# A gated linear attention block and a routed MLP: another order of VectorE's work in the middle periods, an earlier last key sum, two record buffers

## The diff under test

VectorE's multiplies by keys come as calls of their own (`pair`) and no longer inside each odd scan; the calls of the periods are listed anew, with period 0 apart. The split of the normalized input (`attn_split`) goes to the end of the period before, ahead of the last MLP product. The head scale goes ahead of the routing statistics. On GpSimd the columns 9 and 13 of later units wait for the next pair of key multiplies as those of unit 0 do, and the records of the last period are written beside columns 4 to 11 in place of 0 to 7. Record and address have two buffers. TensorE's last key sum goes ahead of the last down product, its first one ahead of a transposition, and some fillers are moved or dropped. ScalarE prepares the gates and the first normalization ahead of the routing's normalization.

```diff
-        where = s1("where", [P, 2, TT], I32)
-        record = s1("record", [P, 2, TT, 4], I32)
+        where = s1("where", [P, 2, 2, TT], I32)
+        record = s1("record", [P, 2, 2, TT, 4], I32)
...
@@ -535,7 +535,7 @@
 
                 n = HD * b + d
                 pool.wait_ge(state_ready, n + 1)
-                if b == 0 and d < HD - 2:
+                if d < HD - 2 and (b == 0 or d in (9, 13)):
                     pool.wait_ge(kv_ready, n - d % 2 + 4)
                 if d == 0:
                     pool.wait_ge(q_ready, b + 1)
@@ -551,19 +551,22 @@
                     pool.wait_ge(record_ready, b + 1)
                     pool.wait_ge(filled, 16)
                 nc.gpsimd.indirect_dma_start(
-                    out=table_dram, out_offset=bass.IndirectOffsetOnAxis(ap=where[:, k, t:t + 1], axis=0),
-                    in_=record[:, k, t, :], in_offset=None).then_inc(recorded, 16)
-                if j == 2 * UNITS[b] - 1 and b + 1 < U:
-                    pool.wait_ge(recorded, 16 * 2 * T0[b + 1])
-                    pool.sem_inc(record_free, 1)
-
-            pool.sem_inc(record_free, 1)
+                    out=table_dram, out_offset=bass.IndirectOffsetOnAxis(ap=where[:, b % 2, k, t:t + 1], axis=0),
+                    in_=record[:, b % 2, k, t, :], in_offset=None).then_inc(recorded, 16)
+
+            def give_record(written):
+                pool.wait_ge(recorded, 16 * 2 * T0[written])
+                pool.sem_inc(record_free, 1)
+
             for p in range(U):
                 for d in range(HD):
                     query(p, d)
-                    if p >= 3 and d < 2 * UNITS[p - 3]:
-                        write_record(p - 3, d)
+                    if p >= 3 and 4 <= d < 4 + 2 * UNITS[p - 3]:
+                        write_record(p - 3, d - 4)
+            give_record(1)
             for b in range(U - 3, U):
+                if b == U - 1:
+                    give_record(U - 1)
                 for j in range(2 * UNITS[b]):
                     write_record(b, j)
                     if b == U - 1:
@@ -756,7 +759,7 @@
             def mlp_turn(b):
                 if b > 0:
                     pe.wait_ge(x3T_ready, KB * b)
-                keep_busy(up_ps[0][:], 5)
+                keep_busy(up_ps[0][:], 3)
                 for kb in range(KB):
                     if b > 0:
                         pe.wait_ge(logits_read, b)
@@ -862,10 +865,10 @@
                     keys(coming)
                 if head >= 0:
                     out_proj(head)
+                if p < U:
+                    sum_keys(p, 0)
                 if routed >= 0:
                     x3_turn(routed)
-                if p < U:
-                    sum_keys(p, 0)
                 if coming < U:
                     values(coming, 0)
                 if routed >= 0:
@@ -890,10 +893,12 @@
                         sum_keys(p, 2)
                     elif f == 4 and p + 2 < U:
                         zn_turn(p + 2)
+                    elif f == MB and p < U:
+                        keep_busy(up_ps[1][:], 3)
+                        sum_keys(p, 3)
+                        keep_busy(up_ps[1][:], 3)
                     elif f == MB + 1 and p < U:
-                        keep_busy(up_ps[0][:], 5)
-                        sum_keys(p, 3)
-                        keep_busy(up_ps[0][:], 3)
+                        keep_busy(up_ps[0][:], 2)
                         head_var(p)
             pe.wait_ge(hT_used, MB * U)
             keep_busy(ring[0][:], 6)
@@ -1177,15 +1182,13 @@
                     head_norm(head)
                 if coming < U:
                     queries(coming)
+                    gate_abs(coming)
+                    gate_soft(coming)
+                if head >= 0:
+                    first_norm(head)
                 if routed >= 0:
                     route_norm(routed)
-                if coming < U:
-                    gate_abs(coming)
-                    gate_soft(coming)
-                if routed >= 0:
                     route_x3(routed)
-                if head >= 0:
-                    first_norm(head)
                 if coming < U:
                     keys(coming)
                 if p + 2 < U:
@@ -1346,10 +1349,6 @@
                     initial = state(b - 1, d)[:, WIDTH[b - 1] - 1:WIDTH[b - 1]]
                 V.tensor_tensor_scan(state(b, d), decay_ps[:, 0:w], kv[n % 4][:, 0:w], initial, ALU.mult,
                                      ALU.add).then_inc(state_ready, 1)
-                if d % 2 == 1 and d + 1 < HD:
-                    key_value(b, d + 1)
-                    key_value(b, d + 2)
-
             def head_gate(b, m):
                 dve.wait_ge(silu_ready, 2 * b + m + 1)
                 dve.wait_ge(o_squared, 2 * b + m + 1)
@@ place @@
-                dve.wait_ge(record_free, b + 1)
+                late(dve, record_free, b - 1)
...
-                V.tensor_copy(where[:, :, 0:n], pos[:, :, 0:n]).then_inc(record_ready, 1)
+                V.tensor_copy(where[:, b % 2, :, 0:n], pos[:, :, 0:n]).then_inc(record_ready, 1)
...
@@ -1539,85 +1538,106 @@
             for p in range(U + 1):
                 head, coming, routed = p - 1, p + 1, p - 2
 
+                def step(*columns):
                     if p < U:
+                        for d in columns:
+                            scan(p, d)
+
+                def pair(d):
+                    if p < U:
+                        key_value(p, d)
+                        key_value(p, d + 1)
+
                 if p == 0:
+                    pair(0)
+                    step(0)
                     second_start()
+                    step(1)
+                    pair(2)
+                    step(2, 3)
+                    pair(4)
                     attn_split(1)
+                    attn_stats(2)
+                    step(4, 5)
+                    pair(6)
+                    step(6)
+                    decay_log(1)
+                    mean_square(2)
+                    scales(2)
+                    step(7)
+                    pair(8)
+                    step(8, 9)
+                    pair(10)
+                    step(10)
+                    for i, (raw, w) in enumerate([(raw_1, w1), (raw_3, w3)]):
+                        dve.wait_ge(w_mlp_hi, i + 1)
+                        low_part(w, raw[:], w_mlp)
+                    head_gate(0, 0)
+                    step(11)
+                    pair(12)
+                    step(12, 13)
+                    pair(14)
+                    step(14, 15)
+                    attn_split(2)
+                    continue
+
+                pair(0)
+                step(0, 1)
+                pair(2)
+                step(2)
+                head_gate(head, 1)
                 if routed >= 0:
                     residual(routed)
+                head_scale(head)
+                step(3)
+                if routed >= 0:
                     route_stats(routed)
                 if p + 2 < U:
                     attn_stats(p + 2)
                 if routed >= 0:
                     route_shift(routed)
                 if coming < U:
                     decay_log(coming)
                 if p + 2 < U:
                     mean_square(p + 2)
+                first_sum(head)
+                pair(4)
+                step(4, 5)
                 if p + 2 < U:
                     scales(p + 2)
                 if routed >= 0:
                     choose(routed)
+                mlp_split(head)
+                pair(6)
+                step(6, 7)
+                mlp(head, 0)
+                pair(8)
+                step(8)
+                mlp(head, 1)
+                step(9)
+                pair(10)
+                if routed >= 0:
+                    numbers(routed)
+                step(10)
+                mlp(head, 2)
+                if p < U:
+                    head_gate(p, 0)
+                step(11)
+                if routed >= 0:
+                    place(routed)
+                pair(12)
+                mlp(head, 3)
+                if p == U:
+                    expert_low(ew1, raw_e1, ew1_hi, 0, ew1_split)
+                step(12, 13)
+                pair(14)
+                mlp(head, 4)
+                step(14, 15)
+                if p + 2 < U:
+                    attn_split(p + 2)
+                mlp(head, 5)
+                if p == U:
+                    expert_low(ew2, raw_e2, ew2_hi, 0, ew2_split)
             residual(U - 1)
             route_stats(U - 1)
             route_shift(U - 1)
```

More of the change, by code:

```diff
@@ L1470, in place @@
                 V.tensor_tensor(taken[:], taken[:], taken_t[:], ALU.add).then_inc(route_chain, 1)
-                dve.wait_ge(record_free, b + 1)
+                late(dve, record_free, b - 1)
                 for k in range(2):
-                    V.tensor_copy(record[:, k, 0:n, 0:2],
+                    V.tensor_copy(record[:, b % 2, k, 0:n, 0:2],
```

(23 more changed lines are left out.)

## What the kernel has to compute

```python
x = L0_attn_x                                   # (4, 512, 256)
x = x + attn(_layernorm(x))                     # below
x = x + moe(_layernorm(x))

def attn(x):                                    # 16 heads, 8 key and 16 value columns per head
    xn = rmsnorm(x, ln1_w)
    q, k, v = xn @ Wq, xn @ Wk * scaling, xn @ Wv
    gk = log_sigmoid(xn @ Wkg1 @ Wkg2 + bkg2) / 16
    g = xn @ Wg + bg
    def step(S, inp):                           # along the 512 tokens
        qt, kt, vt, gt = inp
        S = S * exp(gt)[..., None] + kt[..., None] * vt[..., None, :]
        return S, einsum('bhk,bhkd->bhd', qt, S)
    o = normalized_per_head(scan(step)) * silu(g)
    x = x + o @ Wo
    xn2 = rmsnorm(x, ln2_w)
    return x + silu(xn2 @ W1) * (xn2 @ W3) @ W2  # 704 hidden columns

def moe(x):                                     # F = 1024
    top_val, top_idx = top_k(x @ gate_w + gate_b, 2)
    comb = softmax(top_val) * alpha[top_idx]
    return sum_e comb_e * (gelu(x @ fc1_w[e] + fc1_b[e]) @ fc2_w[e] + fc2_b[e])
```

## The kernel as it stood

| | us |
|---|---|
| median of three runs | 611.45 |
| profiled execution | 606.5 |
| its span | 604.8 |
| TensorE matmuls busy | 520.8 (86%) |
| VectorE busy | 368.7 (61%) |
| ScalarE busy | 288.2 (48%) |
| GpSimd busy | 279.0 (46%) |
| 64 scans | 76.7, 1208 ns each |
| 64 key multiplies | 65.6, 1063 ns each |
| 64 query multiplies on GpSimd | 90.2, 1417 ns each |
| routing statistics of one unit | 1.41 and 0.38 |

### Its profile

The page is one execution under the profiler, slowest core; times in us unless marked ns, Lnnn a source line. Parts: engine busy times, 40 slices in busy tenths (PEclk is TensorE's granted clock), DMA queues, the critical chain, the costliest instruction groups (busy, mean ns, idle before and its releaser), DMA issues.

```text
span 604.8 us, 9700 instructions
## 1 busy us (share of the span) xinstructions
PE 520.8 (86%) x3234; PEld 416.4 (69%) x3234; DVE 368.7 (61%) x671; ACT 288.2 (48%) x526; POOL 279.0 (46%) x248
## 2 busy tenths in 40 slices
PE   8589889998899777988975899999999978898980
PEld 3454357765575555656831599999999978798980
DVE  3699997698789869451541354336535476466351
ACT  4565366238412731175320464538545677476350
POOL 2044633342345554440605523555653576668544
PEclk9889898999898868998985899999999999899996
DMA  7693323224322410050062332334432266435231
GB/s 231 183 282 105 105 70 106 69 71 139 105 71 69 139 37 0 1 184 26 1 203 80 99 134 35 43 53 115 100 52 44 40 179 207 130 107 114 41 48 12
DMA packets 41092, 57.92 MB, mean 96 GB/s; under 512 B 6917, under 2 KB 27418, under 8 KB 40922
## 3 DMA queue, kind: packets, MB, share of 16 engines
q1 hardware_dynamic: 31770, 47.07, 24.5%
q0 software_dynamic: 9280, 10.31, 9.9%
HBM read 46.41 MB, written 12.26 MB: 97 GB/s over the span
## 4 chain that ended last, share of the span: by engine, by line
PE 31%; issue 11%; DMA 6%; POOL 4%; DVE 3%; ACT 1%; DVEq 0%; POOLq 0%; ACTq 0%
DMA out_dram<-y_out,row_out 5%; PE up_ps L367 3%; PE up_ps L368 2%; PE up_ps L369 2%; PE ring L625 2%; PE ring L367 2%; PE ring L369 2%; PE ring L368 2%; PE res_ps L369 2%; PE res_ps L368 2%; PE res_ps L367 2%; POOL routing_table L553 2%; PE mix_ps L369 2%; PE mix_ps L367 2%; PE mix_ps L368 2%
## 5 line engine op out<-in xcount | busy, mean ns | idle before, releaser
L545 POOL TENSOR_TENSOR qs<-state_all,q_sb 128x512 f32<-128x512 f32 x64 | 90.2, 1417 | 149.6 <-DVE state_all L1347 103.7
L592 POOL DMA_INDIRECT out_dram<-y_out,row_out x42 | 84.7, 2016 | 74.3 <-DVE y_out L1693 61.5
L1347 DVE TENSOR_TENSOR_SCAN state_all<-mix_ps,kv 128x512 f32<-128x512 f32 x64 | 76.7, 1208 | 0.1
L1256 ACT CAST hidT<-hid 128x1024 fp32r<-128x1024 f32 x42 | 42.1, 1052 | 68.2 <-PE res_ps L369 62.7
L1333 DVE TENSOR_TENSOR kv<-vrep,k_sb 128x512 f32<-128x512 f32 x64 | 65.6, 1063 | 4.2 <-DMA vrep<-v_rows 4.2
L579 POOL DMA_INDIRECT landing<-normed_rows,row_in x46 | 48.0, 1043 | 24.5 <-POOL row_in L576 16.2
L553 POOL DMA_INDIRECT routing_table<-record,where x32 | 36.2, 1131 | 47.0 <-DVE where L1489 39.1
L1678 DVE TENSOR_TENSOR hidT<-hid,hidT 128x1024 fp32r<-128x1024 f32 x42 | 49.6, 1221 | 12.7 <-ACT hidT L1256 12.7
L367 PE MATMUL up_ps<-xT,ew 128*128 128x256 f32 x168 | 47.8, 284 | 8.7 <-DVE xT L1664 7.1
L367 PE MATMUL ring<-ew,hidT 128*128 128x256 f32 x168 | 50.1, 298 | 2.7 <-DVE hidT L1678 2.7
L368 PE MATMUL ring<-ew,hidT 128*128 128x256 f32 x168 | 48.1, 287 | 0.0
(11 more groups left out here) (237 smaller groups left out, 1383.8 us busy)
## 6 DMA issues: line engine op xcount, KB each, us to landing
vrep<-v_rows SPq DMA_DIRECT2D x64, 256.0 KB, 3.4
raw_e<-in_L_ffn_fc_w_dram SPq DMA_DIRECT2D x16, 1024.0 KB, 5.7
xin<-in_L_attn_x_dram SPq DMA_DIRECT2D x4, 512.0 KB, 5.6
v_rows<-vT SPq DMA_DIRECT2D x8, 256.0 KB, 2.1
out_dram<-x SPq DMA_DIRECT2D x4, 512.0 KB, 3.0
normed_rows<-x SPq DMA_DIRECT2D x4, 512.0 KB, 3.4
b_bc<-in_L_ffn_fc_b_dram SPq DMA_DIRECT2D x1, 1024.0 KB, 6.0
landing<-normed_rows,row_in POOLq DMA_INDIRECT x46, 3.5
```

The source lines that it names most:

```text
L545: nc.gpsimd.tensor_tensor(qs[d % QS][:, 0:w], state(b, d), q_sb[b % 2][:, 0:w], ALU.mult).then_inc(qs_ready, 1)
L592: nc.gpsimd.indirect_dma_start(out=out_rows, out_offset=bass.IndirectOffsetOnAxis(ap=row_out[:, h:h + 1], axis=0), in_=y_out[:, h, :], in_ ...
L1256: nc.scalar.copy(hidT[0][:, fs, :], hid[:, fs, :]).then_inc(hid_hi, 1)
L1347: V.tensor_tensor_scan(state(b, d), decay_ps[:, 0:w], kv[n % 4][:, 0:w], initial, ALU.mult, ALU.add).then_inc(state_ready, 1)
```

## On the chip

New time over old: 0.9572, so faster.

The changed kernel takes 586.08 us (median of four runs, 584.34 to 587.56), the kernel before 612.86 us in the four runs beside it. The ratio is 0.9572 with a 95% interval of 0.951 to 0.9634, so 4.3% faster. The forecast of 606.5 us with a range from 598 to 614 us is missed on the fast side.

The account below looks back on a forecast made before the run. The prediction held that no engine bounds the middle periods alone; a loop of waits sets the period. Its gains, less the later statistics, summed to some 5 us, giving 606.5 us, range 598 to 614.

Parts of the forecast that it names:

- Some 5 us: Whole kernel: about 1 us in the first full period, 1.5 to 2 in each of the next two, under 1 last.
- the 4.55 us ahead of the first product: VectorE's idle wait before the first MLP product: last columns' pair of multiplies and two scans were to move into it.
- the later products coming at TensorE's pace: Later MLP products: filling the wait before the first product was to let them keep TensorE's pace; no separate size given.
- The output projection starts about 1.7 us earlier: Head gate to head scale: routing statistics leave these 3.6 us, so the output projection may start about 1.7 us earlier.
- Two fillers fewer ahead of the MLP transposes: TensorE before the MLP transposes: two fillers fewer are worth 0.8 us, as five take 1.98 us on the chain.
- The multiplies meet GpSimd's work less: VectorE's key multiplies: GpSimd waiting at two columns a period saves up to 2 us of VectorE's time in each of three periods.
- The later routing statistics come straight back: Routing periods: statistics come about 2.5 us later and VectorE already waits for logits, so head gate to MLP split hardly shrinks.
- In the last period it does come back: Last period: the forecast counted a gain of under 1 us there, with the later routing statistics eating into gains.
- The last key sum ahead of one down product counts nothing: TensorE's last key sum, moved ahead of one down product: removes no wait that could be seen, so counted as nothing.
- The expert phase is untouched: Expert phase: claimed to be unaffected by the change, with no gain or loss counted.
- the second record buffer and the later scatters: Record writing: both were said to remove no visible wait and were counted as nothing.

## Afterwards

### Why the prediction was wrong

**The main cause is the order of VectorE's list among the MLP products.** That stretch of the list alone, put into the kernel before, took it from 610.5 to 588.60 us: 21.9 us, where the whole change brings 26.8 us (612.86 to 586.08). All the rest of the change adds 2.5 us to it (588.60 to 586.08), and the intervals of these two kernels overlap. With that stretch alone put back to the old order the changed kernel took 599.15 us, 13 us more. The two runs do not move quite the same: the first also takes the multiplies for columns 6 and 7 from ahead of the MLP split to behind it, the second leaves them behind it. In the first run this goes with 4.6 us less from first residual sum to split.

TensorE's clock is not what tells these kernels apart. Over the three middle periods 0.97 was granted with the stretch put back to old, where they took 164.5 us, and 0.96 in the changed kernel, where they took 155.2 us.

What the stretch does: VectorE works through a fixed list, and in the kernel before scans stood behind waits that had nothing to do with them. Scan 11 stood behind the routing arithmetic, so TensorE waited 3.05 us for its column in the third middle period. Scan 13 and the multiplies for columns 14 and 15 stood behind the fifth product, which itself waited 5.03 us for TensorE. The last scan and the split for the next unit stood behind the last product. In the new list the second scan of a pair fills the wait ahead of the first product, scan 11 goes ahead of the routing, and scans and split go ahead of the products that wait. TensorE is then busy through the whole stretch (24.80 of 24.80 us in the second middle period, and 22.90 of 22.90 in the third), and first to last product takes 73.30 us over three periods in place of 84.35; 9.9 of the 11.05 us lie in the second and third. Which of these moves within the stretch brings how much was not taken apart.

Point by point:

- *"Some 5 us" in all.* The trace has 25.7 us in three full periods, less 1.4 us before the first head gate, 2.2 us in the last period and 2.0 us in the routing of the last unit: 20.1 us. The step that failed is this sum: the filling of VectorE's waits was named for one place, the 4.55 us ahead of the first product, and the later products coming at TensorE's pace got no term of their own. What moves into that place is also less than was said: the multiplies for columns 6 and 7 and scan 7, as scan 6 stood there already. The waits of 3.70 and 5.03 us ahead of the fifth product and of 3.05 us on TensorE at the key sum were not looked for. That later products would come at TensorE's pace was right; its size was missed: it measured 11.05 us in the stretch itself, and last product to next head gate fell by another 3.7 us.
- *The output projection starts about 1.7 us earlier, as the routing statistics leave the time between head gate and head scale.* That time fell from 3.64 to 1.78 us in the second middle period and from 3.64 to 2.71 us in the third, where the head scale then waited 0.85 us for ScalarE.
- *Two fillers fewer ahead of the MLP transposes are worth 0.8 us.* In the chain of the last period below three take 1.29 us, where five took 1.98 us. The effect on the time was not run alone.
- *The multiplies meet GpSimd's work less, "up to 2 us" a period from GpSimd's two waits.* The meeting is real, and its saving was larger: 65.6 us fell to 50.7 us for all multiplies. With the two waits out of the changed kernel they cost 59.1 us, so 6.5 us come by the rest of the change and 8.4 us by the waits, where up to 6 us were forecast. But that kernel took 584.45 us, no longer than with the waits. So this term gains nothing measurable in the new order. In the old one it counts: with GpSimd waiting at each odd column, the kernel before took 600.35 us, 9.4 us less. The Trainium skill (SBUF — State Buffer, "Who interferes with whom") says that a VectorE instruction with two inputs in SBUF contends with a GpSimd instruction that reads SBUF. The trace agrees: a pair took 2.33 us beside GpSimd's multiplies and 1.26 us apart from them, and the scans, which read one input from PSUM, took 1.21 us throughout.
- *The later routing statistics come straight back, so head gate to MLP split hardly shrinks in the periods that route.* Wrong in the middle periods: from head gate to split the time fell from 39.0 to 33.8 us over the two that route, and from 16.4 to 12.9 us in the first. Three parts of it were not counted. The multiplies for columns 6 and 7 no longer stand between the logits and the split; with the MLP stretch alone new, that interval fell from 5.49 and 5.48 us to 3.22 us each. The first residual sum goes ahead of a scan and a pair of multiplies; put back there, the kernel took 589.01 us, 3 us more (the intervals overlap), of which the trace shows nearly all in the one period without routing. And ScalarE normalizes for that sum ahead of its wait for the statistics. With ScalarE's and TensorE's lists old the kernel took 596.42 us, ScalarE stood 3.81 us for the statistics, and VectorE's first sum waited 2.27 us for ScalarE. So where VectorE's list put the statistics later, ScalarE's list had to follow. With all of VectorE's and GpSimd's lists new and ScalarE's and TensorE's old the time is 7.8 us above that with the MLP stretch alone new (596.42 and 588.60): the rest of VectorE's and GpSimd's new lists costs time as long as the other two lists are old. ScalarE's share of this was not run apart from TensorE's.
- *In the last period it does come back.* This is the chain of waits of the changed kernel there:

```profile
233.01 1.92 PE res_ps L800 x8
...
237.23 0.70 ACT head_rstd L1075
...
238.61 1.29 DVE ogT L1364 x2
239.90 1.33 DVE stats L1408 x4
...
246.10 3.39 PE up_ps L818 x16
249.49 1.29 PE up_ps L628 x3
```

The head scale waits for the squares, which stand behind the last down product (L800, 1.92 us). The statistics follow the head scale, and the logits' 16 small matmuls (L818) took 3.39 us where the kernel before had 1.95 us. What differs in that row is TensorE's clock: 0.54 was granted there, and 1.00 in the kernel before. The logits of the last unit, behind this period, took 3.58 us at 0.50 and 1.95 us at 1.00. With only GpSimd's two waits taken out of the changed kernel, and TensorE's list as it is, these two rows took 2.22 and 1.95 us, so this part of the loss varies from kernel to kernel. The period is 2.2 us longer, where under 1 us of gain was forecast.
- *The last key sum ahead of one down product counts nothing.* Last product to next head gate fell from 5.67 to 3.30 us in the last of the three periods, and was 5.70 us with the old lists of TensorE and ScalarE. ScalarE's four waits for the sums of squares grew from 7.4 to 15.2 us in turn. The effect on the time alone was not run, nor were the second record buffer and the later scatters.
- *The expert phase is untouched.* Right: from the last record's issue to the end it is 278.2 us before and 277.9 us after. In the other six kernels, which have the same expert phase, it took 274.1 to 282.3 us, so the spans of single executions differ by up to 8 us there.

The trace accounts for 20.4 us, the medians for 26.8 us. The profiled execution of the kernel before, 606.5 us, lies at the fast end of its runs (606.25 to 614.81 over all comparisons), and its median beside the experiments was 609.75 and 610.5 us, so some 2 to 3 us of the 26.8 are the spread of that median; the rest of the difference is that of one execution to another.

### What to carry to other kernels

When engines run fixed lists, go along the list of the busy one and ask at each wait what behind it was ready; each such operation can go ahead of the wait, and what hangs on it on other engines (here a query multiply and a key sum) comes earlier too. Price a reordering by all waits of a period on both engines, not by the one that is longest in the view at hand. And where one engine's list is changed, look at the engines that wait for its results: with ScalarE's and TensorE's lists left old, the kernel took 596.42 us in place of 586.08, so 10.3 of the 26.8 us were lost.

### What the runs showed of the hardware that was not expected

Time saved at an operation and time saved in the kernel came far apart. In the old order, with GpSimd made to wait at each odd column, 20.9 us less of key multiplies gave 9.4 us; in the new one, with GpSimd's waits taken out, 8.4 us more of them cost nothing.

A head scale, which also has both inputs in SBUF, met GpSimd's multiply in the first middle period after: the pair took 2.02 us where others took 1.27 to 1.29. VectorE's and GpSimd's rows:

```profile
78.35 2.02 DVE L1364 TENSOR_TENSOR ogT<-ogT,head_rstd 128x512 f32<-128x512 f32 x2
```

```profile
77.93 1.30 POOL L545 TENSOR_TENSOR qs<-state_all,q_sb 128x512 f32<-128x512 f32 x1 [1.76 <-DVE state_all L1350]
```

A wait of TensorE cost more than its length, as the granted clock was lower behind it. TensorE has two clock levels, 1.2 and 2.4 GHz. In the kernel before it stood 3.05 us at the key sum, and in the 3.15 us that followed the clock was granted at 0.53, near the lower level: the sum took 1.93 us where others took 1.06, and the next matmuls 0.80 and 0.62 us before they came back to 0.39 at a clock of 1.00. The 16 small logit matmuls show the same two levels: 1.95 us at 1.00, 3.58 us at 0.50.
